# The first gate chunk of a fused attention and mixture-of-experts kernel moved into the sampling's last unit

## Chip, cores and metric

The kernel runs on one core of one Trainium2 chip, as a single launch. The metric is the device time of that launch in microseconds; runs of one kernel are summed up by their median. Times inside an execution come from one execution recorded by the hardware profiler; they count from its first instruction, and its span runs to the last one.

## What is computed

The input x holds 4 sequences of 1024 tokens with 256 channels, 4096 tokens in all. Two blocks follow one another, each with a residual sum and a layer norm behind it.

The first block samples. For each token it makes a frequency, a phase and a decay from x, places 33 sampling points around the token, gathers x there and sums the points per head (8 heads of 32 channels) with softmax weights times an exponential envelope. Then comes a gate, and it is the part of interest here:

```python
se = jax.nn.sigmoid(jax.nn.silu(out @ w_se1 + b_se1) @ w_se2 + b_se2)
out = out * se
out = jax.nn.silu(out @ w_out)
...
x = _layernorm(x + out)
```

`w_se1` has shape 256 x 64 ("squeeze"), `w_se2` 64 x 256 ("excite"). The sigmoid is computed as half of one plus Tanh of half the argument, so `th` below is Tanh, the gated product is (th + 1) * out, and the missing half stands as a scale in the Silu of the output product.

The second block is a transformer layer: layer norm, attention with 16 heads of 16 channels within groups of 1024 tokens, a residual sum, layer norm, and 8 experts with one expert per token.

## The kernel before, in words

The program is written engine by engine. Each stage is one `nc.Block()`; inside it every engine has its own list of instructions in the order of the source, and the engines meet only through semaphores. All engines pass from one block to the next together. No scheduler reorders anything: what is written behind a wait on an engine stays behind it. `build` (L50) allocates SBUF buffers in nested scopes: those of the sampling live in a scope that ends before the gate's are allocated, so the two stages use the same memory at different times.

**Sampling** (`wave_sampling`, L283). The work is cut into 8 units (`n` from 0 to 7, two per sequence, 512 tokens each). In a unit, ScalarE writes exponentials `ws_A` for each head (L491), TensorE turns them chunk by chunk into a ring of three PSUM buffers `ws_pA` (`turn`, L733; 27 chunks to a unit), VectorE multiplies each chunk by a mask into `ws_AT` (L603), and TensorE multiplies these by x into `ws_acc`, four heads (one half, `hq`) at a time (`products`: edges L746, then six groups of other widths, L755). The second half's products of a unit lie between the turns of the next unit. Those of the last unit have no next unit, and stand at the end: L807 loops over `products(7, 1, 1, i)`. ScalarE copies each finished half out of PSUM (`drain`, L497), and SyncE stores it to the scratch tensor `outT` in DRAM (`store`, L412). At its end SyncE waits until all 16 stores have landed (L431).

**Gate and projections** (`gate_and_project`, L862). 8 chunks of 512 tokens. For chunk i:

- SyncE loads the sums `gp_oT` from `outT` (`load_sums`, L920) into one of two buffers, and x into `gp_x` (`load_x`, L924).
- TensorE: `squeeze` (L1217, into `gp_pA`). ScalarE: Silu into `gp_s` (L991). TensorE: `excite` (L1227, into `gp_pO`). ScalarE: Tanh into `gp_th` (L999). VectorE: gated product `gp_gated` (L1073). TensorE: output product (L1258). ScalarE: Silu into `gp_so` (L1004).
- VectorE adds x (`gp_res`, L1103) and takes the statistics (L1106, L1111). GpSimd makes two inverse roots from them in six small instructions (L1174 to L1180). After the first root VectorE scales `gp_y` (L1122), after the second `gp_n` (L1128, four instructions); TensorE turns `gp_n` (L1282), and the q, k and v products of the chunk follow during the next chunk (L1199, L1205).

The chunks are interleaved: squeeze and excite of chunk i+1 stand between the output product of chunk i and its turns, and on VectorE the gated product of i+1 stands behind the scalings `gp_n` of i. Chunk 0 has nothing ahead of it: its `load_sums`, squeeze, Silu, excite, Tanh and gated product stand one behind the other at the head of the block. VectorE there halves the bias of excite (`gp_hb`, L1056), and GpSimd sets constants: `gp_eps`, `gp_power`, the ones in `gp_v`, and rows of ones in the four `at_k` buffers of the attention (L1162 to L1167), all before its first chunk.

The attention, the routing and the experts follow in blocks of their own.

Of the kernel before, what the change touches and what calls it, by code (L numbers as in the profile page):

```python
# [5 lines left out]
BF16 = mybir.dt.bfloat16  # L6
# [5 lines left out]
P = 128  # L12
# [43 lines left out]
def build(nc, io, dr):  # L56

    with ExitStack() as top:
# [17 lines left out]
        gates_in = sem("gate_weights_in")  # L76
        with ExitStack() as wave:
# [8 lines left out]
            wave_sampling(nc, sem, sb, ps, io, dr, ident, identb, par, weights, grid, gate_loads, gates_in)  # L86
# [17 lines left out]
        with ExitStack() as ctx:  # L104
            project_and_route(nc, sem, lambda *a: sb(ctx, *a), lambda *a: ps(ctx, *a), io, dr, ident, projs, projs_in, expert, at, first_in, first_loaded,
                              [(s, 32 * (B * H // 2 // 4)) for s in y_out], row, row_in, w1, w1_in)
# [176 lines left out]
def wave_sampling(nc, sem, sb, ps, io, dr, ident, identb, par, A, grid, later, later_in):  # L283
# [42 lines left out]
    with ExitStack() as ctx:  # L326
        AT = [sb(ctx, f"ws_AT{q}", [P, HEADS, P]) for q in range(2)]
        KB = [sb(ctx, f"ws_steps{g}", [P, WTOT], BF16) for g in range(2)]
        HB = sb(ctx, "ws_hit", [P, WTOT], BF16)
        HT = [sb(ctx, f"ws_hitT{g}", [P, NS + G, P], BF16) for g in range(2)]  # L330
# [4 lines left out]
        xb = [sb(ctx, f"ws_x{i}", [P, BT, C]) for i in range(2)]  # L335
        xe = [sb(ctx, f"ws_xe{i}", [P, BT, WH, WD]) for i in range(2)]
# [4 lines left out]
        acc = [ps(ctx, f"ws_acc{i}", [P, G * P]) for i in range(2)]  # L341
        rows_made, xe_zero = sem("ws_rows_made"), sem("ws_xe_zero")
# [4 lines left out]
        ot_out = [sem(f"ws_ot_out{i}") for i in range(2)]  # L347
# [49 lines left out]
        with nc.Block() as block, nc.allow_non_contiguous_dma(reason="per-channel vectors"):  # L397
            @block.sync
            def _(sp):
# [13 lines left out]

                sp.wait_ge(xe_zero, 3)
# [49 lines left out]
            def _(a):  # L464
# [82 lines left out]
                drain(2 * B - 1, 0)  # L547
                drain(2 * B - 1, 1)

            @block.vector  # L550
            def _(dve):
# [148 lines left out]
                unit(2 * B - 1, 1, False, True)  # L700

            @block.tensor
            def _(pe):
# [104 lines left out]
                for i in range(NJ):  # L808
                    products(2 * B - 1, 1, 1, i)

# [51 lines left out]
def gate_and_project(nc, sem, sb, ps, io, dr, ident, weights, w_in, att):  # L862
# [10 lines left out]
    hb2 = sb("gp_hb2", [P, KC])  # L873
    oT, xc = sb("gp_oT", [P, 2, KC, N]), sb("gp_x", [P, T, C])
    s1, th, gated = sb("gp_s1", [P, HALF]), sb("gp_th", [P, KC, N]), sb("gp_gated", [P, KC, N])
# [16 lines left out]
    o_in, x_in, ones, half = (sem("gp_" + n) for n in ("o_in", "x_in", "consts", "half_bias"))  # L892
    se1, silu1, se2, tanhed, gate, outed, silu3 = (sem("gp_" + n) for n in ("se1", "silu1", "se2", "tanh", "gated", "wout", "silu3"))
# [20 lines left out]
    with nc.Block() as block, nc.allow_non_contiguous_dma(reason="per-channel vectors"):  # L914
        @block.sync
        def _(sp):
            def load_sums(i):
                if i >= 2:
                    sp.wait_ge(se1, i)
                sp.dma_start(oT[:, bass.ds(i % 2, 1), :, :].rearrange("p o k n -> p (o k) n"), oT_d[:, :, bass.ds(i * N, N)]).then_inc(o_in, 16)  # L920

            def load_x(i):
                sp.wait_ge(added, i)
                sp.dma_start(xc[:], tokens(x_d, i)).then_inc(x_in, 16)  # L924
# [41 lines left out]

            load_sums(0)
            load_x(0)
            sp.wait_ge(se1, 1)
            load_sums(1)  # L970
# [13 lines left out]
        def _(a):  # L984
            a.wait_ge(half, 1)

            def gate_in(i):
# [3 lines left out]
                nc.scalar.activation(s1[:], p1, ACT.Silu, bias=bse1[:, 0:1]).then_inc(silu1, 1)  # L991
# [1183 lines left out]
```

## Time and profile before

| what | us |
|---|---|
| median of 3 runs | 1713.1 (lowest 1712.34) |
| profiled execution, its own time | 1711.22 |
| its span, first to last instruction | 1709.5 |
| sampling's first loads to its last store issue | 48.5 to 363.7 |
| gate and projections | 365.8 to about 553.4 |
| attention, routing, experts | from 553.7 to the end |

Busy shares over the span: TensorE 91%, VectorE 78%, ScalarE 60%, GpSimd 12%. A share is a mean over stages with different limits. A row of a timeline gives the start, the duration, the engine, the source line, the operation, what it writes and reads, and how many instructions are merged in it; in brackets stands how long the engine was idle before it and what released it. PE is TensorE (PEld its weight loads), ACT ScalarE, DVE VectorE, POOL GpSimd, SPq SyncE's queue, in which only the issue of a DMA shows. An fp32 product counts as two instructions in the trace and as one in the order of instructions.

### The profile page before, as it was taken

The numbers are of one execution on the slowest core, as the hardware profiler recorded it, in microseconds if no ns is written. First come the engines' busy times: TensorE is split into PE (matmuls) and PEld (weight loads), VectorE is DVE, ScalarE is ACT, GpSimd is POOL, SyncE is SP. The second block draws the span as 40 slices with busy tenths as digits, with TensorE's granted clock in tenths as the row PEclk, the third lists the DMA queues.
The fourth block names the chain that finished last, engine by engine and source line by source line (L and its number), as shares of the span: only waits on it lengthen the run. The fifth ranks groups of instructions, "written<-read, shape, count | busy, mean of one in ns | idle before, by whom it ended". The sixth has DMA issues, their size and how long they took to land. (4 is left out here: it accounts for less than half of the span.)

```text
span 1709.5 us, 32696 instructions
## 1 busy us (share of the span) xinstructions
PE 1559.5 (91%) x10146; PEld 855.3 (50%) x10146; DVE 1337.7 (78%) x2953; ACT 1017.5 (60%) x1739; POOL 200.1 (12%) x369
## 2 busy tenths in 40 slices
PE   6579999978998999999999999999998877999997
PEld 5466566545554223223323232333222766999997
DVE  4889999835677888888888888988883575777773
ACT  3399999924444777777677777767777442222221
POOL 1211121122110000000000000000000261222222
PEclk9789999989999999999999999999999988999999
DMA  3300110014865422222212221222111567565551
GB/s 104 87 1 20 42 48 20 13 56 148 245 206 202 94 69 51 53 67 68 63 49 64 69 65 43 62 69 68 52 31 44 157 238 267 198 204 205 204 206 54
DMA packets 159152, 171.32 MB, mean 100 GB/s; under 512 B 73102, under 2 KB 119183, under 8 KB 158992
## 3 DMA queue, kind: packets, MB, share of 16 engines
q1 hardware_dynamic: 153008, 155.54, 30.3%
q0 software_dynamic: 4432, 12.66, 1.9%
q8 instruction: 62, 1.02, 0.3%
q10 hardware_dynamic: 1552, 1.30, 0.2%
q14 instruction: 98, 0.80, 0.2%
HBM read 120.73 MB, written 49.23 MB: 99 GB/s over the span
## 5 line engine op out<-in xcount | busy, mean ns | idle before, releaser
L1442 ACT ACTIVATE at_p<-at_pst 128x512 f32<-128x512 f32 x1024 | 539.8, 601 | 218.6 <-PE at_pst L1540 210.0
L1455 DVE TENSOR_REDUCE at_mx<-at_pmx 128x1 f32<-128x512 f32 x980 | 620.0, 681 | 62.0 <-PE at_pmx L1521 61.0
L1521 PE MATMUL at_pmx<-at_k,at_q 96*128 96x512 bf16 x980 | 375.2, 383 | 1.3 <-DVE at_mx L1455 1.2
L1540 PE MATMUL at_pst<-at_q,at_k 99*128 99x512 bf16 x1024 | 351.7, 381 | 14.8 <-ACT at_p L1442 11.5
L1550 PE MATMUL at_pacc<-at_p,at_v 128*32 128x512 f32 x2048 | 272.7, 604 | 0.9 <-ACT at_p L1442 0.7
L1521 PEld LDWEIGHTS at_pmx<-at_k,at_q 96*128 96x128 bf16 x980 | 95.0, 97 | 238.6 <-DVE at_mx L1455 176.6
L491 ACT ACTIVATE ws_A<-ws_steps,par_beta,par_alpha 128x672 f32<-128x672 bf16 (+2 forms) x256 | 200.1, 855 | 4.5 <-issue 3.9
L603 DVE TENSOR_TENSOR ws_AT<-ws_pA,ws_hitT 128x768 f32<-128x768 f32 (+1 forms) x192 | 180.3, 950 | 20.2 <-PE ws_pA L733 19.1
L1540 PEld LDWEIGHTS at_pst<-at_q,at_k 99*128 99x128 bf16 x1024 | 99.2, 98 | 160.4 <-ACT at_p L1442 97.9
L733 PE MATMUL ws_pA<-ident,ws_A 128*128 128x128 f32 x1088 | 151.1, 285 | 25.9 <-ACT ws_A L491 23.5
L733 PEld LDWEIGHTS ws_pA<-ident,ws_A 128*128 128x128 f32 x1088 | 121.0, 145 | 85.6 <-ACT ws_A L491 40.9
L2065 ACT ACTIVATE ex_hT<-ex_pH 128x1024 f32<-128x1024 f32 x39 | 39.9, 1024 | 202.4 <-PE ex_pH L2120 202.4
L2080 DVE STREAM_TRANSPOSE ex_zr<-ex_row 32x64 f32<-32x64 f32 x608 | 143.2, 236 | 20.7 <-DMA ex_row<-scratch_routed 12.8
L2120 PE MATMUL ex_pH<-ex_zT,ex_w 128*128 128x128 f32 x1248 | 147.7, 277 | 2.9 <-ACT ex_zT L2058 2.9
L2120 PEld LDWEIGHTS ex_pH<-ex_zT,ex_w 128*128 128x128 f32 x1248 | 147.2, 194 | 5.4 <-issue 3.4
L2130 PE MATMUL ex_pY<-w,ex_hT 128*128 x624 | 141.2, 379 | 0.7 <-DVE ex_x L2090 0.7
L2130 PEld LDWEIGHTS ex_pY<-w,ex_hT 128*128 128x128 f32 x624 | 115.6, 190 | 15.2 <-issue 1.1
L1696 POOL MEMSET pg_eps<- 128x1 f32 x1 | 0.1, 104 | 799.2 <-POOLq L1328 799.2
L1550 PEld LDWEIGHTS at_pacc<-at_p,at_v 128*32 128x32 f32 x2048 | 40.8, 108 | 93.6 <-ACT at_p L1442 58.5
L755 PE MATMUL ws_acc<-ws_AT,ws_x 128*32 128x384 f32 (+3 forms) x768 | 77.4, 479 | 0.0
L1199 PE MATMUL gp_pQ<-gp_zT,gp_wqkv 128*128 128x512 f32 x128 | 61.7, 608 | 0.0
L1018 ACT ACTIVATE gp_split<-gp_rest 128x512 bf16<-128x512 f32 x32 | 20.1, 630 | 62.3 <-DVE gp_rest L1062 62.3
(249 smaller groups left out, 1490.9 us busy)
## 6 DMA issues: line engine op xcount, KB each, us to landing
ex_w<-in_L_ffn_w SPq DMA_DIRECT2D x39, 1024.0 KB, 5.2
at_q<-scratch_qs SPq DMA_DIRECT2D x192, 64.0 KB, 2.7
at_k<-scratch_ks SPq DMA_DIRECT2D x192, 64.0 KB, 2.7
ex_row<-scratch_routed SPq DMA_DIRECT2D x39, 258.0 KB, 5.0
scratch_v<-gp_v SPq DMA_DIRECT2D x8, 1024.0 KB, 7.8
at_v<-scratch_v SPq DMA_DIRECT2D x32, 256.0 KB, 3.3
w<-in_L_ffn_w SPq DMA_DIRECT2D x16, 512.0 KB, 4.2
scratch_qs<-gp_split SPq DMA_DIRECT2D x16, 384.0 KB, 3.1
```

The source lines that it names most:

```text
L491: nc.scalar.activation(A[:, h % QUAD, cols(g, r)], KB[g][:, cols(g, r)], ACT.Exp, bias=par["beta"][:, t, h], scale=par["alpha"][:, t, h]). ...
L603: v.tensor_tensor(AT[h // QUAD][:, home(h, m[0]):home(h, m[-1]) + 1, :].rearrange("p s l -> p (s l)"), p[:, 0:len(m) * P], mask, ALU.mult) ...
L733: last = nc.tensor.transpose(p[:, to], a, ident[:])
L755: last = nc.tensor.matmul(acc[hq][h4 * WD:(h4 + 1) * WD, rs[0] * P:(rs[-1] + 1) * P], xb[at][:, j, h * WD:(h + 1) * WD], AT[hq][:, home(h, ...
L1442: a.activation(pt[k // 2 % 4][:, k % 2, :], pst[bank(k)][:], ACT.Exp).then_inc(exped, 1)
L1455: v.reduce_max(mx[u % 2][:, m // 2, m % 2:m % 2 + 1], pmx[bank(m)][:], AX.X).then_inc(red, 1)
L1521: nc.tensor.matmul(pmx[bank(m)][:], qst[u][0:ROWS, h, nt * P:(nt + 1) * P], kst[u][0:ROWS, h, kh * HALF:(kh + 1) * HALF], start=True, stop ...
L1540: nc.tensor.matmul(pst[bank(k)][:], kst[u][:, h, t * P:(t + 1) * P], qst[u][:, h, p * HALF:(p + 1) * HALF], start=True, stop=True).then_in ...
L1550: last = nc.tensor.matmul(pacc[at:at + 2 * DK, :], vst[u][:, s, h, :], pt[(2 * s + p) % 4][:, h, :], start=(s == 0), stop=(s == BT - 1))
L2080: last = v.transpose(zr[j % 2][c * Q:(c + 1) * Q, :, q * Q:(q + 1) * Q], z[q * Q:(q + 1) * Q, :, c * Q:(c + 1) * Q])
L2120: last = nc.tensor.matmul(pH[:, c, :], w1[j % WBUFS][:, k, c * P:(c + 1) * P], zT[:, k, :], start=(k == 0), stop=(k == KC - 1))
L2130: last = nc.tensor.matmul(pY[:], hT[j % 2][:, c, :], w2[:, c, bass.ds(e, 1), :], start=(c == 0), stop=(c == HC - 1))
```

## The change

Chunk 0 of the gate goes from the load of its sums to its gated product inside the sampling's block, in its last unit. The buffers that it needs (`gp_oT`, `gp_x`, `gp_s`, `gp_th`, `gp_gated`) can't be allocated beside the sampling's, so they become views on sampling buffers that have had their last use by then: a new class `Opening` allocates the first x buffer, the first edge buffer, the first steps buffer and the first mask buffer for the whole program (`lent_x`, `lent_xe`, `lent_steps`, `lent_hits`) and hands them to both stages. The gate keeps them for all its chunks, and the routing stage uses `lent_x` for its residuals. In PSUM squeeze and excite of chunk 0 use two buffers of the sampling's ring.

The core of the diff:

```diff
+                def open_gate():
+                    sp.wait_ge(mm, MM0 + (2 * B - 2) * 2)
+                    for hq in range(2):
+                        sp.wait_ge(ot_out[hq], 16 * 2)
+                    for i in range(2):
+                        sp.dma_start(opening.oT[:, i, :, :], dr["outT"].rearrange("(k p) n -> p k n", p=P)[:, :, i * (G * P):(i + 1) * (G * P)]).then_inc(opening.o_in[i], 16)
+                    sp.wait_ge(ready, READY0 + (2 * B - 1) * (WH * G))
+                    sp.dma_start(opening.xc, io["L0_attn_x"].rearrange("b l c -> (b l) c")[0:G * P, :].rearrange("(t p) c -> p t c", p=P)).then_inc(opening.x_in, 16)
...
                 store(2 * B - 2, 1)
+                open_gate()
                 store(2 * B - 1, 0)
                 store(2 * B - 1, 1)
-                for hq in range(2):
-                    sp.wait_ge(ot_out[hq], 16 * 2 * B)
...
                 drain(2 * B - 1, 0)
+                a.wait_ge(later_in, 16 * len(later))
+                a.wait_ge(opening.se1, 1)
+                nc.scalar.activation(opening.s1, squeezed, ACT.Silu, bias=gates[4][:, 0:1]).then_inc(opening.silu1, 1)
+                a.wait_ge(opening.half, 1)
+                a.wait_ge(opening.se2, opening.EXCITES)
+                for k in range(KC):
+                    nc.scalar.activation(opening.th[:, k, :].rearrange("p (h n) -> p h n", h=2), excited[:, :, k, :], ACT.Tanh,
+                                         bias=opening.hb2[:, k:k + 1], scale=0.5).then_inc(opening.tanhed, 1)
                 drain(2 * B - 1, 1)
...
                 unit(2 * B - 1, 1, False, True)
+                dve.wait_ge(later_in, 16 * len(later))
+                v.tensor_scalar(opening.hb2[:], gates[5][:], 0.5, None, ALU.mult).then_inc(opening.half, 1)
+                dve.wait_ge(opening.tanhed, KC)
+                dve.wait_ge(opening.o_in[0], 16)
+                v.scalar_tensor_tensor(out=opening.gated, in0=opening.th, scalar=1.0, in1=opening.oT[:, 0, :, :],
+                                       op0=ALU.add, op1=ALU.mult).then_inc(opening.gate, 1)
...
                 unit(2 * B - 1, 1, False, True)
-                for i in range(NJ):
+                pe.wait_ge(later_in, 16 * len(later))
+                pe.wait_ge(opening.o_in[0], 16)
+                pe.wait_ge(free, 2 * B * UCH + 1)
+                for k in range(KC):
+                    for h in range(2):
+                        last = nc.tensor.matmul(squeezed[h * SE:(h + 1) * SE, :], gates[0][:, k, :],
+                                                opening.oT[:, 0, k, h * opening.HALF:(h + 1) * opening.HALF], start=(k == 0), stop=(k == KC - 1))
+                last.then_inc(opening.se1, 1)
+                for i in range(2):
                     products(2 * B - 1, 1, 1, i)
+                pe.wait_ge(opening.silu1, 1)
+                pe.wait_ge(free, 2 * B * UCH + 2)
+                for k in range(KC):
+                    for h in range(2):
+                        nc.tensor.matmul(excited[:, h, k, :], gates[1][h * SE:(h + 1) * SE, k, :], opening.s1[h * SE:(h + 1) * SE, :],
+                                         start=True, stop=True).then_inc(opening.se2, 1)
+                for i in range(2, NJ):
+                    products(2 * B - 1, 1, 1, i)
```

In the gate the heads of the engines' lists lose what has moved. The stores that the sampling no longer awaits are awaited where their source or their data is touched: by GpSimd before it writes `gp_v`, and by SyncE before it loads the sums of a chunk. GpSimd's rows of ones move behind its first chunk:

```diff
             def load_sums(i):
-                if i >= 2:
-                    sp.wait_ge(se1, i)
+                sp.wait_ge(se1, i)
+                for stored in opening.out_stored:
+                    sp.wait_ge(stored, 16 * (i + 1))
...
-            load_sums(0)
-            load_x(0)
-            sp.wait_ge(se1, 1)
-            load_sums(1)
...
             def values(c, q):
+                if c == 0:
+                    a.wait_ge(ones, 3)
...
             g.memset(power[:], -0.5).then_inc(ones, 1)
+            for stored in opening.out_stored:
+                pool.wait_ge(stored, 16 * CHUNKS)
             g.memset(vb[:, :, :, DK:2 * DK], 1.0).then_inc(ones, 1)
             pool.wait_ge(ones, 3)
-            for k in att.kst:
-                g.memset(k[att.ROWS:att.FULL, :, :], 1.0).then_inc(att.one_rows, 1)
-            pool.wait_ge(att.one_rows, att.RING)
...
-            for i in range(CHUNKS):
+            chunk(0)
+            for k in att.kst:
+                g.memset(k[att.ROWS:att.FULL, :, :], 1.0).then_inc(att.one_rows, 1)
+            pool.wait_ge(att.one_rows, att.RING)
+            for i in range(1, CHUNKS):
                 chunk(i)
```

TensorE at the end of the sampling and the head of the gate, before (`ws_acc` are the products, `gp_wse` the weights of squeeze and excite; the two branches are the block change):

```order
L755 MATMUL ws_acc<-ws_AT,ws_x 32x384 x4
L746 MATMUL ws_acc<-ws_AT,ws_xe 32x128 x16
L755 MATMUL ws_acc<-ws_AT,ws_x 32x128 x4
L755 MATMUL ws_acc<-ws_AT,ws_x 32x256 x4
L755 MATMUL ws_acc<-ws_AT,ws_x 32x384 x4
L755 MATMUL ws_acc<-ws_AT,ws_x 32x512 x8
L755 MATMUL ws_acc<-ws_AT,ws_x 32x384 x4
L397 UNCONDITIONAL_BRANCH
L1185 UNCONDITIONAL_BRANCH
L1217 MATMUL gp_pA<-gp_oT,gp_wse 64x256 x4
L1227 MATMUL gp_pO<-gp_s,gp_wse 128x256 x4
L1258 MATMUL gp_pO<-gp_wout,gp_gated 128x256 x8
```

The same place now:

```order
L780 MATMUL ws_acc<-ws_AT,ws_x 32x384 x4
L838 MATMUL ws_pA<-lent_x,gp_wse 64x256 x4
L771 MATMUL ws_acc<-ws_AT,ws_xe 32x128 x16
L780 MATMUL ws_acc<-ws_AT,ws_x 32x128 x4
L847 MATMUL ws_pA<-lent_hits,gp_wse 128x256 x4
L780 MATMUL ws_acc<-ws_AT,ws_x 32x256 x4
L780 MATMUL ws_acc<-ws_AT,ws_x 32x384 x4
L780 MATMUL ws_acc<-ws_AT,ws_x 32x512 x8
L780 MATMUL ws_acc<-ws_AT,ws_x 32x384 x4
L399 UNCONDITIONAL_BRANCH
L1240 UNCONDITIONAL_BRANCH
L1313 MATMUL gp_pO<-gp_wout,lent_xe 128x256 x8
```

Squeeze (L838) now stands ahead of the last half's products and excite (L847) behind their first group; the gate's block begins with the output product.

GpSimd at the head of the gate, before (`at_k` are the rows of ones, `gp_ve` to `gp_rs` the two roots of a chunk):

```order
L1162 MEMSET gp_eps 128x4
L1163 MEMSET gp_power 128x4
L1164 MEMSET gp_v 128x64x16
L1167 MEMSET at_k 3x2048 x4
L1174 TENSOR_TENSOR gp_ve<-gp_mv,gp_eps 128x4
L1175 TENSOR_TENSOR gp_rs<-gp_ve,gp_power 128x4
```

The same place now:

```order
L1214 MEMSET gp_eps 128x4
L1215 MEMSET gp_power 128x4
L1218 MEMSET gp_v 128x64x16
L1225 TENSOR_TENSOR gp_ve<-gp_mv,gp_eps 128x4
L1226 TENSOR_TENSOR gp_rs<-gp_ve,gp_power 128x4
L1228 TENSOR_TENSOR gp_vn<-gp_mv,gp_rs 128x4
L1229 TENSOR_TENSOR gp_ve<-gp_vn,gp_rs 128x4
L1230 TENSOR_TENSOR gp_vn<-gp_ve,gp_eps 128x4
L1231 TENSOR_TENSOR gp_rs<-gp_vn,gp_power 128x4
L1235 MEMSET at_k 3x2048 x4
L1225 TENSOR_TENSOR gp_ve<-gp_mv,gp_eps 128x4
```

The four memsets of `at_k` (L1235) have moved from ahead of the first chunk's roots to between the first chunk's and the second's.

## Rows read from the trace of the kernel before

**Rows 1.** The page's busy tenths of TensorE in 40 equal slices.

```profile
PE   6579999978998999999999999999998877999997
```

**Rows 2.** Timeline from 343 to 395: start, duration, engine, line, operation, idle time.

```profile
343.80 19.86 SPq L412 DMA_DIRECT2D scratch_outT<-ws_ot  x3
...
357.93 1.08 PE L746 MATMUL ws_acc<-ws_AT,ws_xe 128*32 128x128 f32 x32 [0.40 <-DVE ws_AT L603]
358.82 3.84 PE L755 MATMUL ws_acc<-ws_AT,ws_x 128*32 128x128 f32 x48
...
362.73 0.58 ACT L497 COPY ws_ot<-ws_acc 128x512 f32<-128x512 f32 x1 [4.55 <-PE ws_acc L755]
365.80 0.37 SPq L920 DMA_DIRECT2D gp_oT<-scratch_outT  x1
...
369.62 1.98 PE L1217 MATMUL gp_pA<-gp_oT,gp_wse 128*64 128x256 f32 x8 [6.96 <-DMA gp_oT<-scratch_outT]
...
371.68 1.28 ACT L991 ACT_TABLE_LOAD   x1 [8.37 <-PE gp_pA L1217]
...
373.50 2.08 PE L1227 MATMUL gp_pO<-gp_s,gp_wse 64*128 64x256 f32 x8 [1.90 <-ACT gp_s L991]
375.65 1.26 ACT L999 ACTIVATE gp_th<-gp_pO,gp_hb 128x512 f32<-128x512 f32 x2 [2.21 <-PE gp_pO L1227]
376.95 1.22 DVE L1073 SCALAR_TENSOR_TENSOR gp_gated<-gp_th,gp_oT 128x1024 f32<-128x1024 f32 x1 [10.11 <-ACT gp_th L999]
...
378.23 6.49 PE L1258 MATMUL gp_pO<-gp_wout,gp_gated 128*128 128x256 f32 x16 [2.65 <-DVE gp_gated L1073]
...
384.65 1.08 PE L1217 MATMUL gp_pA<-gp_oT,gp_wse 128*64 128x256 f32 x8
...
386.31 1.13 PE L1227 MATMUL gp_pO<-gp_s,gp_wse 64*128 64x256 f32 x8 [0.57 <-ACT gp_s L991]
...
392.43 1.14 DVE L1128 TENSOR_SCALAR gp_n<-gp_y,gp_rs 128x256 f32<-128x256 f32 x4 [0.59 <-POOL gp_rs L1180]
...
394.75 5.07 PE L1258 MATMUL gp_pO<-gp_wout,gp_gated 128*128 128x256 f32 x16
```

**Rows 3.** Windows of 1 us: busy PE, PEld, DVE, ACT, POOL; PEclk, DMA share, GB/s.

```profile
366.00:367.00 1.00, 0.00 (x0) 0.00 (x0) 0.84 (x1) 0.00 (x0) 0.94 (x2) 0.90 0.24 35
...
383.00:384.00 1.00, 1.00 (x4) 0.76 (x3) 0.00 (x0) 0.00 (x0) 0.00 (x0) 0.57 0.00 0
```

**Rows 4.** Timeline of the third chunk's output product.

```profile
414.14 3.72 PE L1258 MATMUL gp_pO<-gp_wout,gp_gated 128*128 128x256 f32 x16
```

**Rows 5.** The tile gp_oT: from issue to landing of its eight loads.

```profile
DMA to landing us min/median/max: 3.6/4.6/6.2
```

**Rows 6.** Timeline of the block change from the gate to the attention.

```profile
553.16 0.20 ACT L1050 ACTIVATE gp_warm<-gp_hb 128x1 f32<-128x1 f32 x1
...
554.02 0.59 PE L1540 MATMUL at_pst<-at_q,at_k 99*128 99x512 bf16 x2 [2.13 <-PEq L914]
```

**Rows 7.** Timeline of GpSimd's memsets and VectorE, at the sampling's and the gate's start.

```profile
44.75 3.62 POOL L441 MEMSET ws_xe<- 128x2048 f32 x2
...
45.84 0.76 DVE L651 TENSOR_SCALAR par_freq<-ws_AT 128x32 f32<-128x32 f32 x1
...
46.67 0.19 DVE L654 TENSOR_TENSOR par_mid<-par_lpos,par_phase 128x32 f32<-128x32 f32 x1
46.78 1.63 DVE L655 TENSOR_SCALAR ws_AT<-ws_AT 128x32 f32<-128x32 f32 x1
...
365.84 1.00 DVE L1056 TENSOR_SCALAR gp_hb<-gp_bse 128x2 f32<-128x2 f32 x1 [7.97 <-PEq L397]
365.87 0.95 POOL L1164 MEMSET gp_v<- 128x1024 f32 x1
366.88 7.03 POOL L1167 MEMSET at_k<- 3x2048 bf16 x4
```

**Rows 8.** Timeline of GpSimd's first instruction of the second chunk.

```profile
404.19 0.20 POOL L1174 TENSOR_TENSOR gp_ve<-gp_mv,gp_eps 128x4 f32<-128x4 f32 x1 [11.80 <-DVE gp_mv L1111]
```

More of the change, by code:

```diff
@@ L105, in build @@
             project_and_route(nc, sem, lambda *a: sb(ctx, *a), lambda *a: ps(ctx, *a), io, dr, ident, projs, projs_in, expert, at, first_in, first_loaded,
-                              [(s, 32 * (B * H // 2 // 4)) for s in y_out], row, row_in, w1, w1_in)
+                              [(s, 32 * (B * H // 2 // 4)) for s in y_out], row, row_in, w1, w1_in, opening.residuals)
         with ExitStack() as ctx:
@@ L280, in _, with wave_sampling @@
             dve.wait_ge(qkd, B)
-def wave_sampling(nc, sem, sb, ps, io, dr, ident, identb, par, A, grid, later, later_in):
+def wave_sampling(nc, sem, sb, ps, io, dr, ident, identb, par, A, grid, gates, later, later_in, opening):
     MAGIC = 1.5 * 2.0 ** 23
@@ L334, in wave_sampling @@
         step, size = ([sb(ctx, f"ws_{n}{i}", [P, WMAX], BF16) for i in range(2)] for n in ("step", "size"))
-        xb = [sb(ctx, f"ws_x{i}", [P, BT, C]) for i in range(2)]
-        xe = [sb(ctx, f"ws_xe{i}", [P, BT, WH, WD]) for i in range(2)]
+        xb = [opening.x, sb(ctx, "ws_x", [P, BT, C])]
+        xe = [opening.xe, sb(ctx, "ws_xe", [P, BT, WH, WD])]
         zero = sb(ctx, "ws_zero", [P, 1])
@@ L346, in wave_sampling @@
         ready, full, free, mm, acc_out = (sem("ws_" + n) for n in ("exp", "chunk_full", "chunk_free", "products", "acc_out"))
-        ot_out = [sem(f"ws_ot_out{i}") for i in range(2)]
+        ot_out = opening.out_stored
         x = io["L0_attn_x"].rearrange("b (t p) c -> b p t c", p=P)
@@ L891, in gate_and_project @@
     pQ = [ps(f"gp_pQ{i}", [P, N]) for i in range(3)]
-    o_in, x_in, ones, half = (sem("gp_" + n) for n in ("o_in", "x_in", "consts", "half_bias"))
-    se1, silu1, se2, tanhed, gate, outed, silu3 = (sem("gp_" + n) for n in ("se1", "silu1", "se2", "tanh", "gated", "wout", "silu3"))
+    o_in, x_in = opening.o_in, opening.x_in
+    se1, silu1, se2, tanhed, gate = opening.se1, opening.silu1, opening.se2, opening.tanhed, opening.gate
+    ones, outed, silu3 = (sem("gp_" + n) for n in ("consts", "wout", "silu3"))
     added, stats, aggred, inv, y0d, n1d, turned, zd = (sem("gp_" + n) for n in ("added", "stats", "aggr", "rstd", "y0", "n1", "turned", "z"))
@@ L1054, in _ @@
             v = nc.vector
-            dve.wait_ge(w_in, WAITS)
-            v.tensor_scalar(hb2[:], bse2[:], 0.5, None, ALU.mult).then_inc(half, 1)
             def remain(c, q):
@@ L1283, in chunk @@
                 last.then_inc(turned, 1)
-            squeeze(0)
-            excite(0)
             ahead(pe, chunk)
@@ L1630, in project_and_route @@
     exf, atf, js128 = (sb("pg_" + n, [1, MT]) for n in ("exf", "atf", "js128"))
-    x2 = [sb(f"pg_x2{i}", [P, T, C]) for i in range(2)]
     st, mv, seen = sb("pg_st", [P, T, 6]), sb("pg_mv", [P, T, 2]), sb("pg_seen", [P, 1])
```

56 lines of the change are left out of this document (33 added, 23 removed).

## The prediction

> **What bounds the kernel now.** I read the slices first (one is 42.7 us). TensorE is at 0.9 of its time or more in most, and the ninth, which holds the passage from the sampling to the gate, is at 0.7 [rows 1]. No engine bounds the program there; a chain does. So I took the timeline of that passage, and follow who ends last, from the last products of the sampling to the first output product of the gate [rows 2]:
>
> - TensorE's last products end at 358.82 + 3.84 = 362.66. ScalarE copies the sums out until 363.31, and SyncE's last issue of a store ends at 343.80 + 19.86 = 363.66. SyncE then awaits the landing, and the gate's first load is issued at 365.80: 2.14 after the issue.
> - The load of the sums lands, and squeeze starts at 369.62: 3.82.
> - Squeeze, table load, Silu, excite, Tanh and the gated product stand one behind the other: 1.98, then 1.90 up to the excite at 373.50, 2.08 for it, Tanh from 375.65 and the product from 376.95. The output product starts at 378.23.
>
> From 362.66 to 378.23 are 15.57 us in which TensorE works 4.06. The windows show the rest: the granted clock falls from 1.00 to 0.50 at about 366.8 (0.90 in the slice from 366 is 0.8 us at 1.00 and 0.2 at 0.50), 4.1 us after TensorE fell idle, and comes back at about 383.9 [rows 3], so the first output product takes 6.49 [rows 2] where the third takes 3.72 [rows 4]. After that a recurrence binds the chunks: output product, Silu, residual, statistics, GpSimd's two roots, the four scalings gp_n on VectorE, the next gated product behind them, the next output product. What comes later than its time in the first chunk stays late.
>
> **The change, part by part** (times of the profiled execution).
>
> *The sampling's tail grows.* TensorE is through with the first half's products at 357.53: the row at 357.93 waited 0.40 for VectorE's last mask product [rows 2]. The squeeze needs only the third chunk from the end out of its buffer, so it starts at about 357.6. At full clock it takes 1.08, as the second chunk's does, to 358.7; the 0.40 of waiting vanishes beneath it. The edge products (1.08) and the first group follow and end at about 359.8. Excite waits for ScalarE: 1.90 after squeeze's end in the rows, table load included, so 360.6. It ends at 361.7 (1.13, the second chunk's). The 48 instructions of the six groups take 3.84, of which the first group has 128 of 2176 columns, 0.23; the other five take 3.6, and start 0.19 ahead of the modelled end before them, as those of 358.82 do. So TensorE ends at 361.7 - 0.2 + 3.6 = 365.1 instead of 362.66: 2.45 later. Lower bound: the two additions at full clock less the wait, 1.8. Upper: squeeze, 1.90 and excite all bare and at the first chunk's durations, 5.96 less 0.40, 5.6. I take 2.45, because the clock is at 1.00 until 366 and the neighbours' rows are at that clock. Tanh (1.26) and the gated product (1.22) end near 364.2, beneath TensorE's last groups. If that cover went, they would be 2.5 behind the excite.
>
> *The seam shrinks.* Copy and issue still follow TensorE: 1.00, so SyncE is done at 366.1. Its wait for the landing goes (2.14), as does the load (3.82), since SyncE issues it behind the store at 343.80, some 13 us before it is needed, and loads of this tensor land within 3.6 to 6.2 [rows 5]. The three issues stand in SyncE's queue ahead of the last two stores, the first of which isn't wanted before 358.2. The block change itself stays. At the gate's end ScalarE is the last engine done, at 553.36, and TensorE starts at 554.02, 0.66 later [rows 6]; its idle time there is 2.13, which I keep as the upper bound. So the output product starts at 366.1 + 0.66 = 366.75 instead of 378.23: 11.5 us gained.
>
> *The first output product runs at full clock.* TensorE's pause becomes 365.1 to 366.75, 1.7 us, and the clock held 4.1 us of idleness before. So 3.72 instead of 6.49: 2.77 gained, nothing at worst.
>
> *The stores' landing moves to GpSimd.* The last one lands at about 368.2, the memset of gp_v (0.95, the row at 365.87 [rows 7]) ends at 369.2, and GpSimd's first chunk is wanted only behind the output product's end (370.5), its Silu, the residual and the statistics. It is hidden. In SyncE's load of chunk 2 the added waits are long over.
>
> *GpSimd's memsets of at_k move behind its first chunk.* This is the price. Before, their 7.03 us lay beside an idle VectorE [rows 7]. Now they start the instant GpSimd has made the second root, which also releases the four TENSOR_SCALAR gp_n (1.14 in all [rows 2]). At the sampling's start VectorE's TENSOR_SCALARs lie beside two memsets: that of 45.84 ends at 46.60, as the first memset does (half of 3.62 behind 44.75), and that of 46.78 ends at 48.41, as the second does, while a TENSOR_TENSOR between them takes 0.19 [rows 7]. So a scaling behind a memset waits for its end. Whichever starts first here, three or four of the scalings lie behind one memset: 7.03 / 4 = 1.76, and an estimated 0.09 because the interrupted four no longer overlap throughout: 1.85. They got through between two memsets at 46.6, so I charge one. Bounds: 0, if all four pass first; and 7.03, if none passes between memsets, as with gp_hb: issued at 365.84, it ended at 366.84, only with the memset issued at 365.87, behind two short ones [rows 7]. I take 1.85, since the memsets at 44.75 are the ones of the same length. Queued behind the scalings are the gated product of chunk 1 and the transposes of chunk 0, thus the second output product: this is on the path. That product keeps its 5.07 [rows 2], since TensorE's pause ahead of it stays. GpSimd's own queue has room for them: it stood idle for 11.80 between its first and second chunk [rows 8].
>
> The Trainium skill ("SBUF — State Buffer", section "Who interferes with whom") says that VectorE's two-port instructions and GpSimd's share one pair of ports, and that whichever issues first keeps it for the whole instruction while the other is blocked. By that rule the first scaling goes, the rest wait for one memset, and the time is the forecast's; the trace agrees at 46.60 and 48.41. By the row of gp_hb, which issued first and lost, the memsets would win throughout, and the time would be that of the second rival below.
>
> *At nothing:* the lent buffers move no instruction; the wait for the constants ahead of the value copies is over by 369.2, and the first copies stand a chunk later.
>
> **Sum.** 11.48 + 2.77 - 1.85 = 12.4 us. The profiled execution took 1711.2 (span 1709.5 and 1.7 around it), so it would take 1698.8. The median of the runs shown is 1.9 above it: 1713.1 - 12.4 = 1700.7. Nothing behind the gate is tied to an absolute time, so I expect the shift to reach the end whole.
>
> **The rivals.**
>
> 1. *The scalings pass the memsets.* For: the same root releases both engines, and they need but 1.14. Against: the rows at 46.60 and 48.41. 14.25 gained, 1698.9.
> 2. *All four memsets go ahead.* For: the row of gp_hb. Against: the same instants at 46.60. 7.2 gained, 1705.9.
> 3. *The clock falls in the new tail* with its waits for Silu and at the seam. The first output product takes 6.49 again: 9.6 gained, 1703.5. Against: at 366.8 it fell 4.1 us into complete idleness, and neither pause here is half as long.
> 4. *Tail or seam are longer,* because code new at this place starts slowly or the Silu comes late: up to 1.5 at the seam and 3.1 in the tail, 7.8 gained, 1705.3.
> 5. *Slower than before: the opening load is late.* Its wait stands in TensorE's queue ahead of the sampling's last products, so from 357.5 on each microsecond is paid in full. It decides at 13.3 us behind the issue, and the whole turns slower at 13.3 + 12.4 = 25.7. A landing at 30 would give 1717.4. For: nothing but the place. Against: 6.2 as the longest of eight.
>
> That the change would not do what it says (squeeze to gated product inside the sampling) is ruled out by the order of instructions, except through 5.
>
> **How the numbers follow.** Forecast 0.50, rival 1 0.14, rival 2 0.17, rival 3 0.10, rival 4 0.07, rival 5 0.02. The range runs from 1696.5 (rival 1 and 2.4 more, as the profiled run lay 1.9 below the median) to 1707 (rivals 2 to 4 singly). Only two of them together or the fifth lie above. A difference of 2%, 34 us, is about what a measurement of this kernel can tell from no change. None of the gains comes near it: faster 0.01, within 2% 0.97, slower 0.02.
>
> **What would show it.** In the changed profile: squeeze between the two halves' products, near 357.6 and at about 1.1; TensorE's last sampling product near 365.1; no DMA wait at the seam; the output product near 366.8 at 3.7; a memset of at_k beside the gp_n of chunk 0, the last three of which end some 1.8 late; the second output product near 382.3 instead of 394.75; and every later stage earlier by the same. I am wrong if the first output product starts behind 369, or is above 6, if the gp_n of chunk 0 end over 3 us late, or if the attention starts less than 7 us earlier.

## The result: under half of the forecast gain

The changed kernel takes 1707.46 us (median of 19 runs, 1701.48 to 1711.78), the kernel before 1713.1 (median of 19 as well; one of them took 3198.98, and without it the median would be 1713.05): a ratio of 0.9964, with a 95% interval of 0.9955 to 0.9973. That is within 2%, as forecast, but the gain is 5.6 us where 12.4 was forecast, and the time lies 0.5 above the upper end of the range. The profiled execution took 1705.15 us (span 1703.4), 6.07 less than that of before.

The timeline of the same passage in the changed kernel, with columns as in [rows 2]:

```profile
344.52 1.16 SPq L422 DMA_DIRECT2D lent_x<-scratch_outT  x2
...
357.75 1.08 PE L838 MATMUL ws_pA<-lent_x,gp_wse 128*64 128x256 f32 x8
...
358.50 7.97 SPq L414 DMA_DIRECT2D scratch_outT<-ws_ot  x2
...
358.92 1.28 ACT L561 ACT_TABLE_LOAD   x1 [0.45 <-PE ws_pA L838]
...
360.74 1.14 PE L847 MATMUL ws_pA<-lent_hits,gp_wse 64*128 64x256 f32 x8 [0.68 <-ACT lent_hits L561]
361.81 3.65 PE L780 MATMUL ws_acc<-ws_AT,ws_x 128*32 128x256 f32 x40
362.01 1.26 ACT L565 ACTIVATE lent_xe<-ws_pA,gp_hb 128x512 f32<-128x512 f32 x2 [1.32 <-PE ws_pA L847]
363.31 1.23 DVE L724 SCALAR_TENSOR_TENSOR lent_xe<-lent_xe,lent_x 128x1024 f32<-128x1024 f32 x1 [5.07 <-ACT lent_xe L565]
365.52 0.59 ACT L508 COPY ws_ot<-ws_acc 128x512 f32<-128x512 f32 x1 [2.25 <-PE ws_acc L780]
...
367.12 3.69 PE L1313 MATMUL gp_pO<-gp_wout,lent_xe 128*128 128x256 f32 x16 [1.67 <-PEq L399]
368.27 0.95 POOL L1218 MEMSET gp_v<- 128x1024 f32 x1 [1.20 <-DMA scratch_outT<-ws_ot]
...
375.19 0.20 POOL L1225 TENSOR_TENSOR gp_ve<-gp_mv,gp_eps 128x4 f32<-128x4 f32 x1 [5.97 <-DVE gp_mv L1164]
...
378.52 7.65 DVE L1181 TENSOR_SCALAR gp_n<-gp_y,gp_rs 128x256 f32<-128x256 f32 x4 [0.59 <-POOL gp_rs L1231]
378.55 7.47 POOL L1235 MEMSET at_k<- 3x2048 bf16 x4
...
380.64 0.66 PE L1337 MATMUL gp_pA<-ident,gp_n 128*128 128x128 f32 x2 [7.10 <-DVE gp_n L1181]
...
386.09 1.21 DVE L1126 SCALAR_TENSOR_TENSOR lent_xe<-lent_xe,lent_x 128x1024 f32<-128x1024 f32 x1
...
387.35 5.52 PE L1313 MATMUL gp_pO<-gp_wout,lent_xe 128*128 128x256 f32 x16 [0.44 <-DVE lent_xe L1126]
```

Up to 378 us this is the forecast almost line for line. Squeeze (L838), Silu (L561), excite (L847), Tanh (L565) and gated product (L724) stand inside the sampling; TensorE's last product there ends at 361.81 + 3.65 = 365.46. The seam, from there to the output product at 367.12, is 1.66 long, and no load stands in it: SyncE's last issue ends at 358.50 + 7.97 = 366.47, 1.01 behind TensorE, and the block change takes the other 0.65. The output product takes 3.69, as the third chunk's does at full clock (3.72, [rows 4]). GpSimd waits 1.20 for the stores until 368.27, and is free again long before it is wanted at 375.19, where it waits for VectorE's statistics.

Then comes the row that misses: the four scalings gp_n take 7.65 beside the four memsets of at_k, where they took 1.14 in [rows 2]. The gated product at 386.09 stands behind them, and the second output product starts at 387.35: 7.40 earlier than before, not 12.4. The same timeline in narrow stretches, so that single instructions are seen:

```profile
378.52 1.97 DVE L1181 TENSOR_SCALAR gp_n<-gp_y,gp_rs 128x256 f32<-128x256 f32 x1 [0.59 <-POOL gp_rs L1231]
378.55 1.80 POOL L1235 MEMSET at_k<- 3x2048 bf16 x1
...
380.29 1.95 POOL L1235 MEMSET at_k<- 3x2048 bf16 x1
380.42 1.97 DVE L1181 TENSOR_SCALAR gp_n<-gp_y,gp_rs 128x256 f32<-128x256 f32 x1
...
382.18 1.94 POOL L1235 MEMSET at_k<- 3x2048 bf16 x1
```

The two engines go turn by turn. Memset 1 ends at 380.35 and scaling 1 at 380.49. Memset 2 has been issued at 380.29, and ends only 1.75 behind scaling 1's end; scaling 2, issued at 380.42, ends 0.15 behind memset 2. Each scaling pays for a whole memset. The group of that line, with durations in ns (least, median, greatest), has 32 scalings. The 28 behind the first chunk's take 344 to 351 each, as before:

```profile
L1181 DVE TENSOR_SCALAR gp_n<-gp_y,gp_rs x32: 344/346/1974, 378.5 to 523.1; 128x256 f32<-128x256 f32 x32
```

The shift reaches the attention. Its first product starts at 546.40, against 554.02 [rows 6], 7.62 earlier:

```profile
546.40 0.59 PE L1593 MATMUL at_pst<-at_q,at_k 99*128 99x512 bf16 x2 [2.10 <-PEq L975]
```

1.74 of it goes in the routing stage, which lies between GpSimd's first memset there and its first in the experts' stage. Its two ends before, and in the changed kernel:

```profile
1327.61 0.10 POOL L1696 MEMSET pg_eps<- 128x1 f32 x1 [799.17 <-POOLq L1328]
...
1417.34 0.10 POOL L2029 MEMSET ex_eps<- 128x1 f32 x1 [9.71 <-POOLq L1660]
```

```profile
1320.12 0.10 POOL L1748 MEMSET pg_eps<- 128x1 f32 x1 [799.25 <-POOLq L1381]
...
1411.59 0.10 POOL L2081 MEMSET ex_eps<- 128x1 f32 x1 [10.60 <-POOLq L1712]
```

89.73 us became 91.47. In the profiles of the experiments below it was 88.6 to 91.8.

### The profile page after: what moved, and what is told of

Read it like the earlier page. It is cut to its first block and busy times, and to the rows that moved or that the text cites. A ratio compares the mean times of both kernels' runs of the same rounds, so it can differ in the third digit from the quotient of the medians.

```text
span 1703.4 us, 32707 instructions
## 1 busy us (share of the span) xinstructions
PE 1556.5 (91%) x10146; PEld 852.6 (50%) x10146; DVE 1343.5 (79%) x2953; ACT 1017.0 (60%) x1739; POOL 198.9 (12%) x369
## 5 line engine op out<-in xcount | busy, mean ns | idle before, releaser
L502 ACT ACTIVATE ws_A<-ws_steps,par_beta,par_alpha 128x672 f32<-128x672 bf16 (+2 forms) x128 | 99.9, 855 | 2.8 <-issue 2.2
L502 ACT ACTIVATE ws_A<-lent_steps,par_beta,par_alpha 128x672 f32<-128x672 bf16 (+2 forms) x128 | 100.2, 854 | 1.7 <-issue 1.7
L622 DVE TENSOR_TENSOR ws_AT<-ws_pA,lent_hits 128x768 f32<-128x768 f32 (+2 forms) x96 | 90.8, 952 | 10.6 <-PE ws_pA L758 10.0
L622 DVE TENSOR_TENSOR ws_AT<-ws_pA,ws_hitT 128x768 f32<-128x768 f32 (+2 forms) x96 | 89.9, 953 | 9.6 <-PE ws_pA L758 9.2
```

Of the source, the lines that this page charges most:

```text
L502: nc.scalar.activation(A[:, h % QUAD, cols(g, r)], KB[g][:, cols(g, r)], ACT.Exp, bias=par["beta"][:, t, h], scale=par["alpha"][:, t, h]). ...
L622: v.tensor_tensor(AT[h // QUAD][:, home(h, m[0]):home(h, m[-1]) + 1, :].rearrange("p s l -> p (s l)"), p[:, 0:len(m) * P], mask, ALU.mult) ...
```

## The experiments

The theory: the scalings and the memsets exclude each other, each scaling lies behind a whole memset, and that is what is missing. The rivals: the miss comes from elsewhere (the tail, the seam, the clock, a later stage); or the memsets do it, but through the waits between the scalings. One table serves all of them. Seam is the time from TensorE's last product in the sampling to the first output product; chunk is from the first output product's start to the second's; both are from the profiles, as is the time of the first chunk's four scalings. The medians stand beside those of the kernel before in the same job.

| kernel | seam | chunk | scalings | median | before | ratio, 95% interval |
|---|---|---|---|---|---|---|
| before | | 16.52 | 1.14 | 1713.1 | | |
| changed | 1.66 | 20.23 | 7.65 | 1707.46 | 1713.1 | 0.9964 [0.9955, 0.9973] |
| e1 memsets behind the scalings | 1.66 | 13.73 | 1.14 | 1699.32 | 1714.77 | 0.9907 [0.9887, 0.9926] |
| e2 memsets in quarters | 1.66 | 15.11 | 2.53 | 1699.87 | 1714.77 | 0.9899 [0.9883, 0.9916] |
| e3 before, memsets moved | | 23.10 | 7.65 | 1720.14 | 1714.77 | 1.0037 [1.0021, 1.0052] |
| e4 one wait ahead of the scalings | 1.67 | 20.23 | 7.65 | 1706.17 | 1714.77 | 0.9945 [0.9926, 0.9964] |
| f1 memsets ahead of chunk 0 | 1.66 | 14.92 | 1.14 | 1699.36 | 1711.2 | 0.993 [0.9905, 0.9954] |
| f2 e1, stores awaited as before | 3.37 | 13.73 | 1.14 | 1699.17 (1 run) | 1711.2 | |
| f3 scalings as TENSOR_TENSOR | 1.67 | 14.02 | 1.43 | 1698.74 | 1711.2 | 0.9925 [0.9901, 0.995] |
| f4 e1, table loaded early | 1.67 | 13.72 | 1.14 | 1698.98 | 1711.2 | 0.9924 [0.9903, 0.9945] |
| g1 scalings in 32 columns | 1.67 | 21.87 | 9.28 | 1704.33 (1 run) | 1712.49 | |
| g2 f2 again | 3.36 | 15.41 | 1.14 | 1700.26 | 1712.49 | 0.9918 [0.9903, 0.9934] |
| g3 e1 again | 1.67 | 13.72 | 1.14 | 1698.77 | 1712.49 | 0.9913 [0.9898, 0.9927] |

The totals that e1, e2, f1 and f3 expected were counted down from 1707.5, and all four came out 1.7 to 2.8 lower. The kernel before itself has medians from 1711.2 to 1714.77 in these jobs, so a total is compared within its job.

### e1: the memsets wait for the scalings

```diff
             chunk(0)
+            pool.wait_ge(n1d, T)
             for k in att.kst:
```

> One line is added to the changed kernel: GpSimd waits for the four scalings gp_n of chunk 0 before its four at_k memsets. Theory A (each scaling lies behind one whole memset, which makes them 7.65 instead of 1.14 us): scalings back at 1.14, second output product 6.5 earlier, 387.35 - 6.5 = 380.8, the whole at 1707.5 - 6.5 = 1701.0. Theory B (the scalings are late for another reason, as the lent buffers or the new place of the stores' wait): they stay at 7 to 8 us and the time at 1707.5. Theory C (the delay is real but is made up for later in the gate): scalings 1.14, the whole unchanged within 1.5 us.

The timeline, around the scalings:

```profile
377.61 1.14 DVE L1181 TENSOR_SCALAR gp_n<-gp_y,gp_rs 128x256 f32<-128x256 f32 x4 [0.59 <-POOL gp_rs L1231]
...
378.87 7.03 POOL L1236 MEMSET at_k<- 3x2048 bf16 x4 [1.29 <-DVE gp_n L1181]
379.94 5.28 PE L1314 MATMUL gp_pO<-gp_wout,lent_xe 128*128 128x256 f32 x16
```

One wait of GpSimd, and the scalings take 1.14 and the memsets 7.03 again; the chunk is 6.50 shorter, which is the 6.51 that the scalings had lost. In the same job e4, which behaves as the changed kernel does, took 6.85 more. So the loss is there, and it reaches the end.

### e2: each memset in four pieces

```diff
-                g.memset(k[att.ROWS:att.FULL, :, :], 1.0).then_inc(att.one_rows, 1)
-            pool.wait_ge(att.one_rows, att.RING)
+                for h in range(2):
+                    for m in range(2):
+                        g.memset(k[att.ROWS:att.FULL, h, m * (L // 2):(m + 1) * (L // 2)], 1.0).then_inc(att.one_rows, 1)
+            pool.wait_ge(att.one_rows, att.RING * 4)
```

> The four at_k memsets of the changed kernel are cut into sixteen of a quarter each, at the same place. If the two engines take turns, one instruction each, a scaling lies behind one piece of about 0.5 us: four scalings in about 2.4 us, 5.2 less than 7.65, the whole at 1702.3. If the memsets keep VectorE out as long as GpSimd has more of them, the scalings take 7.5 us as before and the time stays at 1707.5.

```profile
379.96 2.53 DVE L1181 TENSOR_SCALAR gp_n<-gp_y,gp_rs 128x256 f32<-128x256 f32 x4 [0.59 <-POOL gp_rs L1231]
...
379.99 8.10 POOL L1237 MEMSET at_k<- 3x512 bf16 x16
```

The scalings now take a third of 7.65: 2.53 / 4 is 0.63 for each, about one piece (8.10 / 16 = 0.51) and a little. The price is the number of scalings times the length of one memset instruction; the memsets' whole work, 7 to 8 us in both, doesn't set it.

### e3: the kernel before, with nothing but the memsets moved

```diff
-            for k in att.kst:
-                g.memset(k[att.ROWS:att.FULL, :, :], 1.0).then_inc(att.one_rows, 1)
-            pool.wait_ge(att.one_rows, att.RING)
...
-            for i in range(CHUNKS):
+            chunk(0)
+            for k in att.kst:
+                g.memset(k[att.ROWS:att.FULL, :, :], 1.0).then_inc(att.one_rows, 1)
+            pool.wait_ge(att.one_rows, att.RING)
+            for i in range(1, CHUNKS):
                 chunk(i)
```

> The kernel before with nothing but the at_k memsets moved behind GpSimd's first chunk. Theory A: the scalings of chunk 0 take 7.65 instead of 1.14, everything behind them is 6.5 later, the whole 1713.1 + 6.5 = 1719.6. Theory B (lent buffers or the stores' wait make the delay): scalings 1.14 and 1713.1.

```profile
392.27 7.65 DVE L1128 TENSOR_SCALAR gp_n<-gp_y,gp_rs 128x256 f32<-128x256 f32 x4 [0.59 <-POOL gp_rs L1177]
392.30 7.48 POOL L1181 MEMSET at_k<- 3x2048 bf16 x4
...
401.10 5.27 PE L1259 MATMUL gp_pO<-gp_wout,gp_gated 128*128 128x256 f32 x16 [0.44 <-DVE gp_gated L1073]
```

The same 7.65 without anything else of the change; the second output product starts at 401.10, 6.35 later than in [rows 2], and the kernel is slower by 0.37% by the ratio, and by 5.4 us by the medians. So this one edit costs about 6 us in both kernels: 5.4 here, and 6.85 between e4 and e1.

### e4: one wait ahead of four scalings in place of one ahead of each

```diff
+                dve.wait_ge(y0d, i * T + T)
                 for t in range(T):
-                    dve.wait_ge(y0d, i * T + t + 1)
```

> In the changed kernel VectorE waits once for all four gp_y ahead of the scalings gp_n, instead of once ahead of each; the memsets stay where they are. If a scaling loses its turn because it is issued only when the one before it is nearly done, the three that are now issued during the first memset pass behind it together: about 2.9 us in all, 4.75 less, the whole at 1702.7. If the turns go one by one whatever is issued, 7.65 and 1707.5.

```profile
379.65 1.80 POOL L1235 MEMSET at_k<- 3x2048 bf16 x1
381.39 1.95 POOL L1235 MEMSET at_k<- 3x2048 bf16 x1
381.52 1.97 DVE L1181 TENSOR_SCALAR gp_n<-gp_y,gp_rs 128x256 f32<-128x256 f32 x1
```

Nothing moves: scaling 2 is again issued 0.13 behind memset 2, and 7.65 stays. That the waits between the scalings make them lose their turns falls.

### f1: the memsets where they were, ahead of chunk 0

```diff
-            chunk(0)
             for k in att.kst:
                 g.memset(k[att.ROWS:att.FULL, :, :], 1.0).then_inc(att.one_rows, 1)
             pool.wait_ge(att.one_rows, att.RING)
-            for i in range(1, CHUNKS):
+            for i in range(CHUNKS):
                 chunk(i)
```

> In the changed kernel the at_k memsets go back ahead of GpSimd's first chunk, behind gp_v. Theory A: the scalings of chunk 0 take 1.14 again, but the memsets run from 369.3 to 376.3, and GpSimd's first root, wanted at 375.19, comes some 1.1 late: 5.4 less than the changed kernel, about 1702. If the place behind chunk 0 had bought anything that counts, this would be slower than 1707.5.

```profile
370.09 7.03 POOL L1234 MEMSET at_k<- 3x2048 bf16 x4
...
377.19 0.20 POOL L1225 TENSOR_TENSOR gp_ve<-gp_mv,gp_eps 128x4 f32<-128x4 f32 x1
...
380.53 1.14 DVE L1181 TENSOR_SCALAR gp_n<-gp_y,gp_rs 128x256 f32<-128x256 f32 x4 [0.59 <-POOL gp_rs L1231]
```

The memsets end at 377.12, and GpSimd's first root waits for nothing else: 9.26 behind the first output product's start (367.93), where it was 8.07 in the changed kernel. That is the 1.19 by which this chunk is longer than e1's. So there was a reason to move the memsets: they no longer fit ahead of chunk 0, by 1.2 us. The move took 6.5 to save 1.2.

### f3: the scalings in another form of instruction

```diff
-                    v.tensor_scalar(n1[:, t, :], y0[:, t, :], rs2[:, t:t + 1], None, ALU.mult).then_inc(n1d, 1)
+                    v.tensor_tensor(n1[:, t, :], y0[:, t, :], rs2[:, t:t + 1].to_broadcast([P, C]), ALU.mult).then_inc(n1d, 1)
```

> In the changed kernel each scaling gp_n becomes a TENSOR_TENSOR with the root read again for every element; the memsets stay beside it. If only the TENSOR_SCALAR form stands behind a memset (the TENSOR_TENSOR of 0.19 at the sampling's start did not), the four take 1.2 to 1.6 and the whole falls to about 1701.5. If any instruction of VectorE waits for its turn, 7.65 and 1707.5.

```profile
379.49 1.43 DVE L1181 TENSOR_TENSOR gp_n<-gp_y,gp_rs 128x256 f32<-128x256 f32 x4 [0.58 <-POOL gp_rs L1231]
379.52 7.03 POOL L1235 MEMSET at_k<- 3x2048 bf16 x4
```

With the memsets left where the change put them, four TENSOR_TENSOR pass beside them in 1.43, and the memsets take their undisturbed 7.03. All 32 scalings of this kernel take 0.42 to 0.43 each, beside memsets or not. It is the form of VectorE's instruction that excludes GpSimd, and not that both engines are busy.

The Trainium skill ("SBUF — State Buffer", "Who interferes with whom") says that tensor_scalar can take the ports that VectorE shares with GpSimd, and that a VectorE instruction with two SBUF inputs contends with a GpSimd instruction that reads SBUF, but not with one that only writes it. A memset only writes, and the trace agrees: 1.43 and 7.03 side by side.

### g1: shorter scalings

```diff
+                    for lo in range(0, C - 32 if i == 0 else 0, 32):
+                        v.tensor_scalar(n1[:, t, lo:lo + 32], y0[:, t, lo:lo + 32], rs2[:, t:t + 1], None, ALU.mult)
+                    lo = C - 32 if i == 0 else 0
-                    v.tensor_scalar(n1[:, t, :], y0[:, t, :], rs2[:, t:t + 1], None, ALU.mult).then_inc(n1d, 1)
+                    v.tensor_scalar(n1[:, t, lo:], y0[:, t, lo:], rs2[:, t:t + 1], None, ALU.mult).then_inc(n1d, 1)
```

> The changed kernel with each of the first chunk's four scalings cut into eight of 32 columns (32 instructions in all, the length of the three that lay behind one memset at the sampling's start), with the memsets beside them as they are. Theory A (the length of the scalings decides: short ones are under way three at a time, and all that are under way get through at the end of one memset): three or four pieces end with each memset, so some 12 to 16 are through when the memsets end, and the rest follow alone at about 0.1 us each: 9 to 9.5 us for all. Theory B (one instruction of VectorE gets through for each memset, however short it is): four pieces are through when the memsets end, and 28 follow: about 10.2 us. Theory C (my prediction's reading: a whole group passes in the first gap): 32 pieces end 1.8 late, about 4.7 us.

The timeline in narrow stretches (merged rows, so a duration runs from the first instruction to the end of the last):

```profile
377.66 1.95 DVE L1182 TENSOR_SCALAR gp_n<-gp_y,gp_rs 128x32 f32<-128x32 f32 x5 [0.59 <-POOL gp_rs L1234]
377.69 1.80 POOL L1238 MEMSET at_k<- 3x2048 bf16 x1
...
381.30 1.92 POOL L1238 MEMSET at_k<- 3x2048 bf16 x1
381.38 1.97 DVE L1182 TENSOR_SCALAR gp_n<-gp_y,gp_rs 128x32 f32<-128x32 f32 x5
...
385.69 1.10 DVE L1182 TENSOR_SCALAR gp_n<-gp_y,gp_rs 128x32 f32<-128x32 f32 x7
```

Five pieces are under way at once and end with one memset, then the next five; what is left when the memsets end runs alone. So how many scalings get through behind one memset depends on their length: five of 32 columns, one of 256. All take 9.28, within Theory A's 9 to 9.5, but that is in part luck: five pass behind each memset and not three or four, so twenty are through when the memsets end, and the other twelve take 0.14 each and not 0.1. The piece that alone signals its end (L1184) passes among the others, at 379.80 with 1.64, so the signals do not set the number.

### f2, g2, g3: the wait for the last stores

f2 and g2 are e1 with the stores awaited at the sampling's end, as before the change; g3 is e1.

```diff
                 store(2 * B - 1, 1)
+                for hq in range(2):
+                    sp.wait_ge(ot_out[hq], 16 * 2 * B)
                 sp.wait_ge(later_in, 16 * len(later))
```

> The version whose memsets wait for the scalings, with SyncE's wait for the landing of the last stores put back at the sampling's end. The pause of TensorE between its last product of the sampling and the first output product was 1.66 in the changed profile; a store lands 2.0 behind the start of its issue, which itself takes 0.33, so it grows by 1.7 to 3.3. If the block change had hidden the landing anyway, it stays at 1.7. The first output product is to stay at 3.7 (the pause is still short of the 4.1 at which the clock fell); if a pause of 3.3 lets the clock fall, it takes up to 6.5.

> The same with SyncE's wait for the last two stores back at the sampling's end. In its profile the seam was 1.70 us longer. If that stays on the path, the median is 1 to 2 us above that of the kernel beside it; if it is made up later (its second output product took 0.8 less, since the clock came back earlier against it), the two agree within 0.7 us.

> The first experiment's kernel again (the changed kernel, with GpSimd's memsets behind the scalings), timed in five rounds beside the next. It should be 13 to 15 us faster than the kernel before, as in its first runs.

The wait makes the seam 1.70 longer in both profiles. Whether it costs more depends on the clock, and that came out in two ways (a granted clock of 1.00 is 2.4 GHz, one of 0.50 is 1.2 GHz). The windows (busy PE, PEld, DVE, ACT and POOL, granted clock, DMA share, GB/s) of f2, and then of g2, the same kernel:

```profile
371.00:373.00 2.00, 2.00 (x11) 1.77 (x10) 0.00 (x0) 0.00 (x0) 0.00 (x0) 1.00 0.00 0
```

```profile
370.00:371.00 1.00, 0.95 (x4) 0.85 (x5) 0.00 (x0) 0.00 (x0) 0.93 (x1) 0.84 0.00 0
371.00:373.00 2.00, 2.00 (x7) 1.55 (x6) 0.00 (x0) 0.00 (x0) 0.00 (x0) 0.50 0.02 4
```

After the same pause of 3.4 us the clock stays at 1.00 in f2, where the first output product takes 3.69, and falls to 0.50 in g2, where it takes 5.38. In the nine profiles with the seam at 1.66 or 1.67 it took 3.69 each time. Part of the cost is made up later: counted from TensorE's last product in the sampling, the second output product starts 1.71 later in f2 than in e1 and 3.38 later in g2 than in g3, and the third 0.88 and 2.92. By the medians the wait costs 1.5 us (1700.26 against 1698.77), but the intervals of the ratios overlap almost wholly, so its size in the total stays open.

### f4: the table for Silu loaded earlier

```diff
+                nc.scalar.activation(warm[:], par["mid"][:, 0:1], ACT.Silu)
                 drain(2 * B - 1, 0)
                 a.wait_ge(later_in, 16 * len(later))
```

These lines are added to e1, with a column `warm` of its own.

> The version whose memsets wait for the scalings, with the Silu table loaded by a Silu of one column right behind ScalarE's last exponentials, while it is idle. TensorE's wait of 0.68 for excite vanishes, and TensorE's last product of the sampling and all behind it are 0.7 earlier: about 1698.6 where that version had 1699.3, which the times can hardly tell, and the rows can. If the table load moves the last copy or nothing at all, the wait stays at 0.7.

```profile
358.75 0.47 ACT L562 ACTIVATE lent_hits<-ws_pA,gp_bse 128x256 f32<-128x256 f32 x1 [0.47 <-PE ws_pA L839]
...
359.81 1.13 PE L848 MATMUL ws_pA<-lent_hits,gp_wse 64*128 64x256 f32 x8
```

Excite no longer waits, and from the squeeze's start (357.56) to the end of TensorE's last product in the sampling (364.52) are 6.96 instead of 7.71. The 0.75 does not show in the medians (1698.98, f1 and f3 within 0.4 of it in the same job).

## Why the prediction was wrong, step by step

*The scalings: mis-sized, 1.85 against 6.51.* The step that failed is the one that reads "They got through between two memsets at 46.6, so I charge one." The rows behind it [rows 7] are TENSOR_SCALARs of 32 columns, of which several are under way at once. Two more of them follow the row of 45.84, and all three end by 46.63, behind one memset:

```profile
45.93 0.68 DVE L652 TENSOR_SCALAR par_phase<-ws_AT 128x32 f32<-128x32 f32 x1
46.02 0.61 DVE L653 TENSOR_SCALAR ws_AT<-ws_AT 128x32 f32<-128x32 f32 x1
```

gp_n has 256 columns. The memsets at 44.75 were indeed of the right length, but the number that passes behind one is a matter of VectorE's instruction: five of 32 columns end with one memset in g1, and one of 256 does in the changed kernel, e3 and e4. The row of gp_hb in the same group, which I put down as the upper bound, was the nearer one in what it showed: it had been issued 0.03 ahead of a memset and ended with it, and so does the first scaling here, 0.03 ahead at 378.52. The place, the engines and the path were right, and so was the condition named for being wrong (the gp_n over 3 us late).

*The rule weighed there.* By the profile's starts the first scaling was issued before the first memset, and the memset still took its undisturbed 1.80 while the scaling took 1.97. The Trainium skill ("SBUF — State Buffer", "Who interferes with whom") has whoever issues first keep the shared ports for the whole instruction. That one waits for all of the other's instruction the trace bears out four times over; that the first start in the profile wins it does not, and the measurement decides.

*Rival 2 had the size, not the mechanism.* It priced all four memsets ahead of the scalings at 7.2 gained, and 7.40 was measured at the second output product. But the engines took turns: the first two transposes of chunk 0 started at 380.64, not behind the fourth memset, which ended at 386.02.

*The tail: right.* 365.1 was forecast for its end, 365.46 measured, of which 0.29 was there before the first instruction of the change ran: VectorE's row of five mask products starts at 343.09, and before at 342.80. Excite does wait for the table load, 0.68, and f4 shows what that costs.

*The seam and the first output product: right.* From the end of TensorE's sampling to the output product are 1.66 us (1.65 forecast), and the product takes 3.69 (3.72). Together they gained 11.11 + 2.80, where 11.48 + 2.77 stood in the sum. The second output product, which was to keep its 5.07, takes 5.52; TensorE had waited 7.10 ahead of the transposes, where it had waited 5.48. The opening load of rival 5, issued at 344.52, kept nobody waiting, and GpSimd's wait for the stores was over before its chunk. One argument for the clock was weaker than the prediction had it. The same trace of the kernel before shows a second fall, in a slice with columns as in [rows 3]:

```profile
390.00:391.00 1.00, 0.00 (x0) 0.00 (x0) 0.54 (x2) 0.00 (x0) 0.82 (x3) 0.85 1.05 403
```

0.85 is 0.7 us at 1.00 and 0.3 at 0.50, so the clock fell at about 390.7, 3.3 us after TensorE's excite of the second chunk ended at 387.44 [rows 2], and not 4.1. The pause of 1.66 is shorter than either; those of f2 and g2 (3.37 and 3.36) are longer than the second.

*The shift reaches the end whole: not quite.* From the attention's start to the end, 7.62 became 6.07; the routing stage lost 1.74, and the rest nearly cancels. These stages scatter from execution to execution. From the attention's start to the span's end are 1155.48 us in the kernel before and 1157.00 in the changed one, but also 1156.34 in e1 and 1159.79 in g3, which are one kernel. The routing stage took 88.58 (g1) to 91.80 (f4) with the changed kernel's code for it, and 89.73 (before) and 88.82 (e3) with the old code, inside that range. So I take the 1.74 for scatter; that the change has no part in it, though its lent x buffer holds this stage's residuals, was not tested.

The miss against the profiled execution adds up: 4.66 (scalings) + 0.29 (later start) + 0.08 (rest of the seam) - 0.03 (output product) - 0.22 (chunks 2 to 8) + 1.55 (behind the gate) = 6.33, which is 12.40 - 6.07. In the median the miss is 6.76. The scalings alone would have given 1700.7 + 4.66 = 1705.4, inside the range; what put the median another 2.1 higher is not shown. It is of the size of the scatter behind the gate, to which I gave nothing, and of that between jobs: e4, whose chunk and scalings take as long as the changed kernel's, gained 8.6 in its job.

With the scalings clear of the memsets the kernel takes 1698.7 to 1699.4 in four versions (e1 and, again, g3; f1; f3; f4). That is 8.1 to 8.7 us below the changed kernel's median, and 6.85 in the one job that has both kinds (e1 against e4). They are not told apart by their medians. f3 needs no wait and leaves the order as the change made it.

## What to carry to other kernels

Before moving a filler instruction of one engine beside short work of another, ask whether the two exclude each other, and price it as about the number of short instructions on the path times the length of one filler instruction, not as one collision. A filler cut into short pieces, put behind the critical instructions, or met by another form of instruction costs little. A row from elsewhere in the trace bounds such a price only if its instruction has the same form and size: several of 32 columns lay behind one memset where one of 256 did.

## What the runs showed of the hardware

- VectorE's TENSOR_SCALAR of 128x256 and GpSimd's memsets alternate one by one, 1.97 each where one takes 0.35 alone (the changed kernel; 7.65 for four in e3 and e4 too); those of 128x32 pass five at a time (g1); a TENSOR_TENSOR of 128x256 passes freely (f3: 0.42 to 0.43 each, with memsets beside it and without).
- The memset covers 3 partitions (3x2048) and the scaling 128 (128x256), and they exclude each other all the same.
- After a pause of TensorE of 3.4 us the granted clock fell in one execution (g2: 0.50, or 1.2 GHz, from 371) and stayed at 1.00 (2.4 GHz) in another of the same kernel (f2). In the two pauses around the first chunk of the kernel before it fell 4.1 and 3.3 us after TensorE fell idle.
